# A ring of eight x buffers, relation weights under the aggregated rows, four bridge steps and no loops in a relational graph layer

## The chip, the cores and the metric

The kernel runs on one core of one Trainium2 chip. The metric is the device time of one launch in microseconds (us). Before the change it is 811.82 us (median of three runs, 810.17 to 816.81). The profile is that of one further execution.

## What is computed

A graph layer over 50,000 nodes with 256 features each and 12,500 edges of 8 relation types, with the edges sorted by destination. Every node's row is normalised and passed through a ReLU; every edge carries its source's row times the matrix of its type; the messages of one destination and type are averaged; the root product and the bias are added, and the ReLU of the sum is added to the input.

```python
h = jnp.maximum(_layernorm(x, axis=-1), 0.0)
# edge_index = [src, dst], seg = dst * 8 + edge_type
sums = jax.ops.segment_sum(h[src], seg, num_segments=n * r)
cnt  = jax.ops.segment_sum(ones, seg, num_segments=n * r)
mean = (sums / jnp.maximum(cnt, 1.0)[:, None]).reshape(n, r, fin)
out  = relu(jnp.einsum('nri,rio->no', mean, W) + h @ W_root + bias)
return x + out
```

## The kernel before

**Steps.** The 50,000 nodes are cut into 98 steps of 512 rows, 128 partitions by four rows. Every step loads its 512 KB of x (`xin`, one of four buffers, L414), takes mean and variance on VectorE (`bn`, L646), the root of the variance on ScalarE (L546), reciprocal and negated mean on VectorE (L655, L657), scale and ReLU on ScalarE (L562), transposes on TensorE (L1030), the copy out of PSUM on ScalarE (L572) and, where a product is split in two float parts, the remainder on VectorE (`hT_b`, L866), then the root product on TensorE (L1068), and ReLU plus input on VectorE into one of two `xout` buffers (L884). SP stores that buffer (L415). A step has two jobs of this kind, "pairs" 0 and 1.

**Kinds of step.** The steps' kinds carry the edge work beside the node work. SORT (steps 0 to 9) ranks the edges by type with TensorE products of one-hot rows; LINK (10 to 13) makes the weights of the means; MSG (14 to 40) has four more jobs a step, each 128 edges: their source rows are gathered by POOL (L492, `xg`), normalised, and multiplied by the matrix of their type out of `w_sb` (L1072), and SP stores the messages in DRAM (`msgs`, L418). BRIDGE (41 to 43) has node work alone, while the last messages reach DRAM and come back through POOL's gathers `mbuf` (L499). AGG (44 to 68) has four jobs a step that take a block of 127 edges, sum the messages by destination (L1087, with a selection matrix `smat` made by VectorE at L856 from a broadcast load that SP issues at L397), add the destination's own root product, and leave the rows in `orow` (L898). ROOT (69 to 97) has node work alone.

**Scatters.** After its last gather POOL scatters `orow` into the output, block by block (L532, 99 of them). Each waits until the steps whose rows it overwrites are stored: SP counts them in `rows_out` by its `relay` (L403), which waits for the store of the step before.

**Order on the queues.** Every engine runs its own program, and semaphores join them. SP does, for step s: wait until both pairs of s are finished; issue the x load of step s+4 into the buffer that has just come free (L414); issue the store of s (L415); in MSG the store of the messages, in AGG the `smat` load for s+2; wait for the store of s-1 (L403). VectorE does in step s: statistics of s+2 (this waits for x), the remainder of pair 1, finish of pair 0 (this waits for the store of s-2, since there are two `xout` buffers), scales of s+2, the remainder of the next step's pair 0, finish of pair 1. POOL gathers the source rows of the next edge step that uses the same slot of four: `next_in_slot(s)` adds four to s until it finds an edge step.

**Loops.** `run_steps` gives each engine a straight program for the first four steps of a kind and for its last ones, and a loop of four steps a turn between them: 4 turns in MSG (steps 18 to 33), 4 in AGG (48 to 63), 5 in ROOT (73 to 92). SORT, LINK and BRIDGE have none. Within a loop the counts that are waited for and the addresses are worked out in registers.

Of the kernel before, what the change touches and what calls it, by code (L numbers as in the profile page):

```python
# [12 lines left out]

P = 128
UNROLL = 4
DENSE, PAIRS = 4, 2
SLOTS = 4
EDGE = 4
# [28 lines left out]
class Plan:  # L47


    def __init__(self, n, f, e, r):  # L50
        self.N, self.F, self.E, self.R = n, f, e, r
        self.GROUP = P * DENSE
        self.STEPS = cdiv(n, self.GROUP)
        self.BLOCK = P - 1
        self.FULL = cdiv(e, self.BLOCK)
        self.BLOCKS = cdiv(self.FULL, EDGE) * EDGE
        self.TILES = cdiv((e + r * (P - 1)) // P, EDGE) * EDGE
        assert self.BLOCKS % SORT_BLOCKS == 0
        lengths = [self.BLOCKS // SORT_BLOCKS, 4, self.TILES // EDGE, 3, self.BLOCKS // EDGE]
        lengths.append(self.STEPS - sum(lengths))  # L60
        assert min(lengths) > 0

        self.first = [sum(lengths[:k]) for k in range(len(lengths) + 1)]

        self.split0 = [sum(n * self.splits(k) for k, n in enumerate(lengths[:kind])) for kind in range(len(lengths))]
        self.job0 = [sum(n * self.jobs_in(k) for k, n in enumerate(lengths[:kind])) for kind in range(len(lengths))]
# [23 lines left out]
class Step:  # L90


    def __init__(self, plan, base, turn=None):
        self.plan, self.base, self.turn = plan, base, turn
        self.slot = base % UNROLL
        self.kind = plan.kind(base)
        self.next_kind = plan.kind(base + 1)

# [53 lines left out]
        return Step(self.plan, self.base + k, self.turn)  # L152


def run_steps(eng, plan, body, ends=None):

    for a, b in zip(plan.first[:-1], plan.first[1:]):
        if b <= (ends or plan.STEPS):  # L160
            head = a + UNROLL
            turns = (min(b, plan.STEPS - 1) - UNROLL - head) // UNROLL
            if turns < 2:
                head, turns = b, 0
            for s in range(a, head):
                body(Step(plan, s))
            if turns:
                with eng.Fori(0, turns) as turn:
                    for c in range(UNROLL):
                        body(Step(plan, head + c, turn))  # L170
            for s in range(head + UNROLL * turns, b):
                body(Step(plan, s))


def build(nc, x, src, dst, etype, W, W_root, bias, out):
# [15 lines left out]
    with ctx:  # L191
# [12 lines left out]
        def sem(name):  # L204
            return ctx.enter_context(nc.semaphore(name))
# [2 lines left out]
        dsts = nc.dram_tensor("dsts", [BLOCKS, P], F32, kind="Internal").ap()  # L208


        w_sb = sb("w_sb", [P, KC * R * F])
        wr_sb = sb("wr_sb", [P, KC, F])

        wr_a = sb("wr_a", [P, KC, F], F32R)
# [12 lines left out]
        packs_i = sb("packs_i", [1, TEVEN // PACK], I32)  # L227
        need_i = sb("need_i", [1, 2, BLOCKS], I32)

        xin = [sb(f"xin{u}", [P, DENSE, F]) for u in range(UNROLL)]  # L230
        xout = [sb(f"xout{u}", [P, DENSE, F]) for u in range(2)]
        xg = [sb(f"xg{u}", [P, EDGE, F]) for u in range(UNROLL)]
        mbuf = [sb(f"mbuf{u}", [P, EDGE, F]) for u in range(UNROLL)]
# [9 lines left out]
        hT_a = [sb(f"hT_a{v}", [P, 2 * KC, P], F32R) for v in range(SLOTS)]  # L243
        hT_b = [sb(f"hT_b{v}", [P, 2 * KC, P], F32R) for v in range(2)]

        upper = pre("upper", [P, P])
        ones = pre("ones", [P, P])
        iota_i = pre("iota_i", [P, P], I32)
# [70 lines left out]
        s_types = sem("s_types")  # L319
        s_need = sem("s_need")  # L320
        s_eps = sem("s_eps")
        x_in = [sem(f"x_in{u}") for u in range(UNROLL)]
        x_out = [sem(f"x_out{u}") for u in range(UNROLL)]
        g_in = [sem(f"g_in{u}") for u in range(UNROLL)]
        m_in = [sem(f"m_in{u}") for u in range(UNROLL)]
# [39 lines left out]
        def _(sp):  # L365
# [16 lines left out]
                sp.dma_start(flat(xin[u]), node_rows(x, Step(pl, u))).then_inc(x_in[u], 16)  # L382
            for k in range(KC):
                sp.dma_start(wr_sb[:, k, :], W_root[k * P:(k + 1) * P, :]).then_inc(s_wr, 16)
            for u in range(2, UNROLL):
                sp.dma_start(flat(xin[u]), node_rows(x, Step(pl, u))).then_inc(x_in[u], 16)
            for k in range(KC):
                sp.dma_start(w_sb[:, k * R * F:(k + 1) * R * F].rearrange("p (r o) -> p r o", r=R),
# [16 lines left out]
            def body(st):  # L405
                u = st.slot
                pos = ORDERS.get(st.kind, ROWS_ONLY).index((1, None))
                sp.wait_ge(fin, st.job(pos, 1))
                last = st.turn is None and st.base == STEPS - 1
                if last:  # L410
                    relay(st.after(-1))
                if st.turn is not None or st.base + UNROLL < STEPS:

                    sp.dma_start(flat(xin[u]), node_rows(x, st.after(UNROLL))).then_inc(x_in[u], 16)  # L414
                sp.dma_start(node_rows(out, st), flat(xout[u % 2])).then_inc(x_out[u], 16)  # L415
                if st.kind == MSG:
                    sp.wait_ge(fin, st.last_job(1))
                    sp.dma_start(msgs[bass.ds(st.nth(EDGE * P), EDGE * P), :].rearrange("(k p) f -> p k f", k=EDGE),  # L418
                                 mbuf[u][:, :, :]).then_inc(m_out[u], 16)
                if st.turn is None and st.base == pl.first[BRIDGE]:  # L420
                    sp.wait_ge(s_dsts, 16)
                    for t in range(2):
                        spread_dst(Step(pl, AGG0 + t))
                if st.kind == AGG and (st.turn is not None or st.base + 2 < ROOT0):
                    sp.wait_ge(fin, st.last_job(1))
                    spread_dst(st.after(2))
                if not last and not (st.turn is None and st.base == 0):
                    relay(st.after(-1))

            run_steps(sp, pl, body)  # L430
            relay(Step(pl, STEPS - 1))


# [105 lines left out]
        def _(act):  # L539
# [9 lines left out]
            def norm(st, j):  # L549
# [9 lines left out]
                else:  # L559
                    for c in range(2):  # L560
                        t = 2 * pair + c
                        ins = nc.scalar.activation(h[v][:, c, :], xin[u][:, t, :], ACT.Relu,  # L562
                                                   scale=rstd[u][:, t:t + 1], bias=nmean[u][:, t:t + 1])
                ins.then_inc(normed, 1)

# [44 lines left out]
                norm(Step(pl, 0), j)  # L610
            act.wait_ge(s_wr, 16 * KC)
            nc.scalar.activation(wr_a[:, :, :], wr_sb[:, :, :], ACT.Copy).then_inc(wa_ready, 1)
            run_steps(act, pl, body)


        @block.vector
        def _(dve):
# [19 lines left out]
            def bn(st, pairs):  # L637

                u = st.slot
                for q in pairs:  # L640
                    if q == 0:
                        dve.wait_ge(x_in[u], st.use(16, 16))
                    if q == DENSE // 2:
                        dve.wait_ge(g_in[u], st.use(16 * EDGE, 16 * EDGE, EDGES))
                    rows2 = xin[u][:, 2 * q:2 * q + 2, :] if q < DENSE // 2 else xg[u][:, 2 * q - DENSE:2 * q - DENSE + 2, :]
                    ins = V.bn_stats(raw[st.slot % 2][:, 2 * q:2 * q + 2, :].rearrange("p t c -> p (t c)"),  # L646
                                     rows2.rearrange("p t f -> p f t"))
                if q == st.pairs() - 1:
# [226 lines left out]
            def finish(st, j):  # L875
# [3 lines left out]
                if pair is not None:  # L879
                    if pair == 0:  # L880
                        if not (st.turn is None and st.base < 2):
                            old = st.after(-2)
                            dve.wait_ge(x_out[old.slot], old.use(16, 16))
                    V.scalar_tensor_tensor(out=xout[u % 2][:, 2 * pair:2 * pair + 2, :], in0=psO[v][:, :, :],  # L884
                                           scalar=0.0, in1=xin[u][:, 2 * pair:2 * pair + 2, :],
                                           op0=ALU.max, op1=ALU.add).then_inc(fin, 1)
                elif st.kind == MSG:
                    if edge == 0:
# [64 lines left out]
                carry_values(c)  # L953
            dve.wait_ge(wa_ready, 1)
            V.tensor_tensor(wr_b[:, :, :], wr_sb[:, :, :], wr_a[:, :, :].bitcast(F32), ALU.subtract).then_inc(wb_ready, 1)
            run_steps(dve, pl, body)


        @block.tensor
        def _(pe):  # L960
# [148 lines left out]
                    for b in sort[SORT_BLOCKS // 2:]:  # L1109
                        permute(b)  # L1110

            run_steps(pe, pl, body)
            last = Step(pl, STEPS - 1)
            product(last, last.jobs()[-1], {})

# [20 lines left out]
```

## Time and profile before

| what | value |
|---|---|
| median of the runs | 811.82 us |
| profiled execution, device time | 814.31 us |
| its span | 812.5 us |
| PE, weight loads, VectorE, ScalarE, POOL busy | 91%, 84%, 81%, 67%, 60% |
| granted TensorE clock, mean | 0.986 |
| DMA traffic | 178.52 MB, mean 220 GB/s |
| x loads, stores of xout | 98 and 98, 512 KB each |
| gathers of x rows, gathers of messages, scatters | 208, 100, 99 |

The span counts from the first to the last event on the core. A transposed or plain matmul of 128x128 or 128x256 takes 274 to 381 ns on the page, but these overlap, so a busy PE isn't yet a PE at its limit: the steps' own pace must be read. L884 appears 196 times, twice a step, and its end of pair 1 is used below as the end of a step.

### The profile page before, as it was taken

What the parts mean: (1) busy time and instruction counts of PE and PEld (TensorE: products, weight loads), DVE (VectorE), ACT (ScalarE), POOL (GpSimd) and SP (SyncE); (2) the same over time, 40 slices, a digit from 0 to 9 for tenths busy, and PEclk for the clock granted to TensorE, in tenths of its full rate; (3) what the DMA queues carried; (4) which work ended last, traced back from release to release, by engine and by line L of the source; (5) the groups of instructions that cost most, each with busy time, mean ns of one, the idle gap of its engine ahead of it and who ended that gap; (6) DMA issues with size and microseconds to landing.
All of it is one profiled execution on the core that took longest, in us unless ns stands there. A gap on an engine that the chain in (4) does not pass through costs nothing.

```text
span 812.5 us, 18761 instructions
## 1 busy us (share of the span) xinstructions
PE 737.3 (91%) x5231; PEld 684.5 (84%) x5232; DVE 660.5 (81%) x1406; ACT 544.2 (67%) x1203; POOL 490.4 (60%) x540
## 2 busy tenths in 40 slices
PE   0399998999999999999799999999999998999891
PEld 0299997889999999989699999989899998888881
DVE  4888969998888888887688888888888887888880
ACT  0244444677788788878488877778777786776760
POOL 5599976334434444444667777777677775666421
PEclk9999999999999999999899999999999999999996
DMA  5133437676777767797877777777777678899861
GB/s 192 39 99 109 137 123 227 198 240 224 263 249 230 273 223 254 251 224 262 284 229 238 229 229 229 225 231 226 219 215 233 224 235 282 286 295 290 272 227 72
DMA packets 68462, 178.52 MB, mean 220 GB/s; under 512 B 10589, under 2 KB 27128, under 8 KB 68406
## 3 DMA queue, kind: packets, MB, share of 16 engines
q1 hardware_dynamic: 48870, 126.05, 48.0%
q0 software_dynamic: 19536, 51.79, 20.5%
q8 instruction: 27, 0.44, 0.2%
q14 instruction: 29, 0.24, 0.1%
HBM read 100.82 MB, written 78.56 MB: 221 GB/s over the span
## 4 chain that ended last, share of the span: by engine, by line
PE 69%; DMA 13%; DVE 11%; issue 3%; ACT 1%; SPq 1%; POOL 1%; DVEq 0%; POOLq 0%; ACTq 0%
PE psO L1068 24%; PE psT L1030 12%; PE psO L1072 10%; PE psO L1082 8%; DMA xin<-in_x_dram 6%; PE psR L987 5%; PE psO L1087 5%; PE psO L1053 3%; DMA smat<-dsts 3%; DMA xg<-in_x_dram,gidx 2%; DVE raw L646 2%; DVE hT_b L866 2%; DVE xout L884 2%; DMA out_dram<-xout 1%; PE psO L1076 1%
## 5 line engine op out<-in xcount | busy, mean ns | idle before, releaser
L492 POOL DMA_INDIRECT xg<-in_x_dram,gidx x208 | 197.8, 951 | 184.5 <-DVE xout L884 106.9
L562 ACT ACTIVATE h<-xin,nmean,rstd 128x256 f32<-128x256 f32 x392 | 212.3, 590 | 31.6 <-DVE nmean L657 30.8
L1030 PE MATMUL psT<-ident,h 128*128 128x128 f32 x1200 | 198.8, 274 | 2.0 <-ACT h L562 1.1
L572 ACT ACTIVATE hT_a<-psT 128x512 fp32r<-128x512 f32 (+1 forms) x278 | 142.5, 513 | 71.4 <-PE psT L1030 67.8
L1030 PEld LDWEIGHTS psT<-ident,h 128*128 128x128 f32 x1200 | 150.8, 142 | 26.0 <-ACT h L562 1.8
L866 DVE TENSOR_TENSOR hT_b<-psT,hT_a 128x512 fp32r<-128x512 f32 (+1 forms) x278 | 161.9, 582 | 6.2 <-ACT hT_a L572 5.2
L884 DVE SCALAR_TENSOR_TENSOR xout<-psO,xin 128x512 f32<-128x512 f32 x196 | 134.3, 685 | 39.0 <-PE psO L1068 36.4
L1068 PE MATMUL psO<-wr_a,hT_a 128*128 128x256 f32 x712 | 147.5, 329 | 0.0
L646 DVE BATCH_NORM_STATS2 raw<-xin 128x6 f32<-128x512 f32 x196 | 132.6, 696 | 18.2 <-DMA xin<-in_x_dram 18.0
L532 POOL DMA_INDIRECT out_dram<-orow,oidx x99 | 97.7, 986 | 74.5 <-issue 51.0
L1068 PE MATMUL psO<-wr_a,hT_b 128*128 128x256 f32 x712 | 116.8, 286 | 18.6 <-DVE hT_b L866 18.5
L557 ACT ACTIVATE h<-xg,nmean,rstd 128x256 f32<-128x256 f32 x208 | 122.8, 590 | 4.5 <-DVE nmean L657 4.5
L499 POOL DMA_INDIRECT mbuf<-msgs,midx x100 | 98.7, 987 | 32.6 <-issue 29.9
L1068 PEld LDWEIGHTS psO<-wr_a,hT_b 128*128 128x128 f32 x712 | 97.2, 190 | 23.0 <-DVE hT_b L866 22.7
L1068 PEld LDWEIGHTS psO<-wr_a,hT_a 128*128 128x128 f32 x712 | 110.5, 190 | 6.8
L1068 PE MATMUL psO<-wr_b,hT_a 128*128 128x256 f32 x712 | 113.2, 281 | 0.0
L1072 PE MATMUL psO<-w_sb,hT 128*128 x432 | 111.8, 381 | 0.0
L1068 PEld LDWEIGHTS psO<-wr_b,hT_a 128*128 128x128 f32 x712 | 97.2, 189 | 0.0
L572 ACT ACTIVATE hT<-psT 128x256 f32<-128x256 f32 (+1 forms) x126 | 52.1, 414 | 56.4 <-PE psT L1030 56.0
L485 POOL TENSOR_SCALAR lanes<-iota_f,coll 128x128 f32<-128x128 f32 x100 | 83.1, 852 | 9.7 <-DVE coll L737 9.7
L1072 PEld LDWEIGHTS psO<-w_sb,hT 128*128 128x128 f32 x432 | 73.6, 190 | 6.1
L646 DVE BATCH_NORM_STATS2 raw<-xg 128x6 f32<-128x512 f32 x104 | 72.1, 696 | 6.3 <-DMA xg<-in_x_dram,gidx 6.3
(185 smaller groups left out, 905.5 us busy)
## 6 DMA issues: line engine op xcount, KB each, us to landing
xin<-in_x_dram SPq DMA_DIRECT2D x98, 512.0 KB, 4.7
out_dram<-xout SPq DMA_DIRECT2D x98, 512.0 KB
msgs<-mbuf SPq DMA_DIRECT2D x27, 512.0 KB, 6.1
smat<-dsts SPq DMA_DIRECT2D x25, 256.0 KB, 5.3
xg<-in_x_dram,gidx POOLq DMA_INDIRECT x208
w_sb<-in_L_gnn_W_dram SPq DMA_DIRECT2D x2, 1024.0 KB, 10.2
mbuf<-msgs,midx POOLq DMA_INDIRECT x100
out_dram<-orow,oidx POOLq DMA_INDIRECT x99
```

Of the source, the lines that this page charges most:

```text
L492: nc.gpsimd.indirect_dma_start(out=xg[st.slot][:, k, :], out_offset=None, in_=x[:, :], in_offset=bass.IndirectOffsetOnAxis(ap=gidx[:, c:c ...
L499: nc.gpsimd.indirect_dma_start(out=mbuf[st.slot][:, k, :], out_offset=None, in_=msgs[:, :], in_offset=bass.IndirectOffsetOnAxis(ap=midx[:, ...
L532: nc.gpsimd.indirect_dma_start(out=out[:, :], out_offset=bass.IndirectOffsetOnAxis(ap=oidx[:, b:b + 1], axis=0), in_=orow[:, b, :], in_off ...
L557: ins = nc.scalar.activation(h[v][:, 0, :], xg[u][:, edge, :], ACT.Relu, scale=rstd[u][:, t:t + 1], bias=nmean[u][:, t:t + 1])
L562: ins = nc.scalar.activation(h[v][:, c, :], xin[u][:, t, :], ACT.Relu, scale=rstd[u][:, t:t + 1], bias=nmean[u][:, t:t + 1])
L572: nc.scalar.activation(into[v][:, 0:n, :], psT[v % 2][:, 0:n, :], ACT.Copy).then_inc(hT_ready, 1)
L646: ins = V.bn_stats(raw[st.slot % 2][:, 2 * q:2 * q + 2, :].rearrange("p t c -> p (t c)"), rows2.rearrange("p t f -> p f t"))
L866: V.tensor_tensor(hT_b[v % 2][:, 0:n, :], psT[v % 2][:, 0:n, :], hT_a[v][:, 0:n, :].bitcast(F32), ALU.subtract).then_inc(hb_ready, 1)
L884: V.scalar_tensor_tensor(out=xout[u % 2][:, 2 * pair:2 * pair + 2, :], in0=psO[v][:, :, :], scalar=0.0, in1=xin[u][:, 2 * pair:2 * pair + ...
L1030: ins = nc.tensor.transpose(psT[v % 2][:, t * KC + k, :], h[v][:, t, k * P:(k + 1) * P], ident[:, :])
L1068: ins = MM(psO[v][:, t, :], left[v % len(left)][:, t * KC + k, :], right[:, k, :], start=False, stop=(i == len(terms) - 1 and t == 1 and k ...
L1072: ins = MM(psO[v][:, 0, :], hT[v][:, k, :], w_sb[:, bass.ds(r * F + k * R * F, F)], start=(k == 0), stop=(k == KC - 1))
```

## The change

The ring of x buffers goes from four to eight, and SP loads x for step s+8 where it loaded it for s+4; before the first step it loads eight steps' x and not four. The room comes from `w_sb` (16 KB a partition), which is now allotted among the buffers of the early stages, under `orow`: its last reader is the last MSG step, the first writer of `orow` there the first AGG step. BRIDGE has four steps (41 to 44), so that AGG is 45 to 69 and ROOT 70 to 97; the sum is still 98. `run_steps` writes all 98 steps out, on all engines. The two `xout` buffers, POOL's program and SP's order within a step stay as they are.

```diff
-        lengths = [self.BLOCKS // SORT_BLOCKS, 4, self.TILES // EDGE, 3, self.BLOCKS // EDGE]
+        lengths = [self.BLOCKS // SORT_BLOCKS, 4, self.TILES // EDGE, 4, self.BLOCKS // EDGE]
...
+        self.xslot = base % XRING
+        self.x_landed = 16 * (base // XRING + 1)
...
-def run_steps(eng, plan, body, ends=None):
...
+def run_steps(plan, body):
+
+    for s in range(plan.STEPS):
+        body(Step(plan, s))
...
-        w_sb = sb("w_sb", [P, KC * R * F])
...
-        xin = [sb(f"xin{u}", [P, DENSE, F]) for u in range(UNROLL)]
+        xin = [sb(f"xin{u}", [P, DENSE, F]) for u in range(XRING)]
...
+        w_sb = pre("w_sb", [P, KC * R * F])
...
-            for u in range(2, UNROLL):
+            for u in range(2, XRING):
                 sp.dma_start(flat(xin[u]), node_rows(x, Step(pl, u))).then_inc(x_in[u], 16)
...
-                if st.turn is not None or st.base + UNROLL < STEPS:
-
-                    sp.dma_start(flat(xin[u]), node_rows(x, st.after(UNROLL))).then_inc(x_in[u], 16)
+                if st.base + XRING < STEPS:
+
+                    sp.dma_start(flat(xin[st.xslot]), node_rows(x, st.after(XRING))).then_inc(x_in[st.xslot], 16)
                 sp.dma_start(node_rows(out, st), flat(xout[u % 2])).then_inc(x_out[u], 16)
...
                     if q == 0:
-                        dve.wait_ge(x_in[u], st.use(16, 16))
+                        dve.wait_ge(x_in[st.xslot], st.x_landed)
```

Three places show what moves. The first is SP's queue ahead of step 0, before and then now.

```order
L382 DMA xin<-in_x_dram 128x1024 x2
L384 DMA wr_sb<-in_L_gnn_W_root_dram 128x256 x2
L386 DMA xin<-in_x_dram 128x1024 x2
L388 DMA w_sb<-in_L_gnn_W_dram 128x8x256 x2
L392 DMA dsts<-rowe 100x128
```

```order
L371 DMA xin<-in_x_dram 128x1024 x2
L373 DMA wr_sb<-in_L_gnn_W_root_dram 128x256 x2
L375 DMA xin<-in_x_dram 128x1024 x6
L377 DMA w_sb<-in_L_gnn_W_dram 128x8x256 x2
L381 DMA dsts<-rowe 100x128
```

Four more x loads stand ahead of the loads of `w_sb` and the store of `dsts`.

The second is POOL's queue from the end of MSG to the start of AGG, before and then now (`xg0` is the source rows' buffer of slot 0, `mbuf0` that of the messages).

```order
L492 DMA xg3<-in_x_dram,gidx 128x256 [waits fin]
L492 DMA xg3<-in_x_dram,gidx 128x256 x3
L492 DMA xg0<-in_x_dram,gidx 128x256 [waits fin]
L492 DMA xg0<-in_x_dram,gidx 128x256 x3
L499 DMA mbuf0<-msgs,midx 128x256 [waits m_out3,m_out2,m_out0,m_out1]
L499 DMA mbuf0<-msgs,midx 128x256 x3
```

```order
L481 DMA xg3<-in_x_dram,gidx 128x256 [waits fin]
L481 DMA xg3<-in_x_dram,gidx 128x256 x3
L481 DMA xg0<-in_x_dram,gidx 128x256 [waits fin]
L481 DMA xg0<-in_x_dram,gidx 128x256 x3
L488 DMA mbuf1<-msgs,midx 128x256 [waits m_out3,m_out2,m_out0,m_out1]
L488 DMA mbuf1<-msgs,midx 128x256 x3
```

The queue is the same, but the first AGG step uses slot 1 now (45) and not slot 0 (44): its source rows, `xg1`, are gathered three MSG steps earlier than the last gather, `xg0`, which was the one that the first AGG step needed.

The third is VectorE in ROOT, within the loop before, and now.

```order
L864 REGISTER_ALU
L44 REGISTER_ALU [waits hT_ready]
L866 TENSOR_TENSOR hT_b0<-psT0,hT_a0 128x512 [waits prods]
L884 SCALAR_TENSOR_TENSOR xout1<-psO3,xin1 128x512 [waits prods]
L642 REGISTER_ALU
L646 BN_STATS raw0<-xin0 128x6 [waits x_in0]
```

```order
L855 TENSOR_TENSOR hT_b0<-psT0,hT_a0 128x512 [waits prods,hT_ready]
L873 SCALAR_TENSOR_TENSOR xout1<-psO3,xin1 128x512 [waits prods]
L635 BN_STATS raw0<-xin4 128x6 [waits x_in4]
```

The register instructions are gone, and two waits stand on one instruction.

## Rows read from the trace of the kernel before

**Rows 1.** Busy time by stretch: bridge steps, most of AGG, ROOT.

```profile
core 0: us, PE busy (x) PEld busy (x) DVE busy (x) ACT busy (x) POOL busy (x), PEclk, DMA share, GB/s
380.85:402.25 21.40, 15.75 (x104) 14.85 (x103) 15.01 (x36) 10.61 (x23) 14.20 (x15) 0.84 0.86 281
409.12:655.85 246.73, 244.71 (x1874) 228.93 (x1873) 211.95 (x501) 194.48 (x457) 182.65 (x189) 1.00 0.74 226
655.85:795.35 139.50, 126.99 (x1000) 120.59 (x998) 114.92 (x230) 95.76 (x201) 74.74 (x76) 1.00 0.82 271
```

**Rows 2.** Waits of VectorE, whole span: us in total, times, longest us.

```profile
DVE raw L646 <- DMA xin<-in_x_dram: 18.0, 18, 1.9
DVE raw L646 <- DMA xg<-in_x_dram,gidx: 6.3, 2, 4.9
DVE smat L856 <- DMA smat<-dsts: 6.2, 14, 0.9
DVE xout L884 <- DMA out_dram<-xout: 1.2, 1, 1.2
```

**Rows 3.** VectorE's timeline in BRIDGE: start us, us, instruction, idle before.

```profile
380.16 0.69 DVE L884 SCALAR_TENSOR_TENSOR xout<-psO,xin 128x512 f32<-128x512 f32 x1
...
391.87 1.30 DVE L646 BATCH_NORM_STATS2 raw<-xg 128x6 f32<-128x512 f32 x2 [4.91 <-DMA xg<-in_x_dram,gidx]
```

**Rows 4.** POOL's timeline: first message gather; first and 89th scatter.

```profile
388.79 0.94 POOL L499 DMA_INDIRECT mbuf<-msgs,midx  x1 [2.42 <-DMA msgs<-mbuf]
...
629.78 1.02 POOL L532 DMA_INDIRECT out_dram<-orow,oidx  x1 [0.30 <-issue]
...
762.31 0.98 POOL L532 DMA_INDIRECT out_dram<-orow,oidx  x1 [0.30 <-issue]
```

**Rows 5.** VectorE's timeline in ROOT, pairs 1 but for 680.92.

```profile
655.16 0.69 DVE L884 SCALAR_TENSOR_TENSOR xout<-psO,xin 128x512 f32<-128x512 f32 x1 [0.50 <-PE psO L1068]
...
662.93 0.68 DVE L884 SCALAR_TENSOR_TENSOR xout<-psO,xin 128x512 f32<-128x512 f32 x1
...
666.84 0.68 DVE L884 SCALAR_TENSOR_TENSOR xout<-psO,xin 128x512 f32<-128x512 f32 x1
...
671.32 0.68 DVE L884 SCALAR_TENSOR_TENSOR xout<-psO,xin 128x512 f32<-128x512 f32 x1
...
680.92 0.69 DVE L884 SCALAR_TENSOR_TENSOR xout<-psO,xin 128x512 f32<-128x512 f32 x1 [1.17 <-DMA out_dram<-xout]
...
682.52 0.68 DVE L884 SCALAR_TENSOR_TENSOR xout<-psO,xin 128x512 f32<-128x512 f32 x1
```

**Rows 6.** SP's waits from 700 to 765 us, and its store's line (duration ns min/median/max).

```profile
SPq L414 <- DVE xout L884: 36.2, 14, 2.9
SPq L403 <- DMA out_dram<-xout: 12.7, 11, 2.0
...
L415 SPq DMA_DIRECT2D out_dram<-xout x98: 332/356/1801, 48.9 to 795.5; - x98
```

**Rows 7.** The chain that ended last, pieces in ROOT: start us, us.

```profile
672.40 8.49 DMA out_dram<-xout
...
697.46 5.57 DMA xin<-in_x_dram
...
795.46 2.61 DMA out_dram<-xout
```

**Rows 8.** VectorE's timeline in AGG: pairs 1 of steps 47, 48 and 49.

```profile
438.68 0.68 DVE L884 SCALAR_TENSOR_TENSOR xout<-psO,xin 128x512 f32<-128x512 f32 x1
...
448.75 0.67 DVE L884 SCALAR_TENSOR_TENSOR xout<-psO,xin 128x512 f32<-128x512 f32 x1
...
459.05 0.68 DVE L884 SCALAR_TENSOR_TENSOR xout<-psO,xin 128x512 f32<-128x512 f32 x1
```

**Rows 9.** Busy time by stretch (columns of rows 1): most of MSG.

```profile
170.00:340.00 170.00, 170.00 (x1159) 155.86 (x1159) 141.82 (x282) 137.09 (x299) 74.78 (x80) 1.00 0.73 245
```

**Rows 10.** The page's row on instruction DMA: packets, MB, share.

```profile
q8 instruction: 27, 0.44, 0.2%
```

More of the change, by code:

```diff
@@ L15 @@
 UNROLL = 4
+XRING = 8
 DENSE, PAIRS = 4, 2
@@ L152, in after @@
         return Step(self.plan, self.base + k, self.turn)
-def run_steps(eng, plan, body, ends=None):
[L159 to L172, printed above, removed]
+def run_steps(plan, body):
+    for s in range(plan.STEPS):
+        body(Step(plan, s))
 def build(nc, x, src, dst, etype, W, W_root, bias, out):
@@ L321, in build @@
         s_eps = sem("s_eps")
-        x_in = [sem(f"x_in{u}") for u in range(UNROLL)]
+        x_in = [sem(f"x_in{u}") for u in range(XRING)]
         x_out = [sem(f"x_out{u}") for u in range(UNROLL)]
@@ L428, in body @@
                     relay(st.after(-1))
-            run_steps(sp, pl, body)
+            run_steps(pl, body)
             relay(Step(pl, STEPS - 1))
@@ L561, in norm @@
                         t = 2 * pair + c
-                        ins = nc.scalar.activation(h[v][:, c, :], xin[u][:, t, :], ACT.Relu,
+                        ins = nc.scalar.activation(h[v][:, c, :], xin[st.xslot][:, t, :], ACT.Relu,
                                                    scale=rstd[u][:, t:t + 1], bias=nmean[u][:, t:t + 1])
@@ L612, in _ @@
             nc.scalar.activation(wr_a[:, :, :], wr_sb[:, :, :], ACT.Copy).then_inc(wa_ready, 1)
-            run_steps(act, pl, body)
+            run_steps(pl, body)
         @block.vector
@@ L641, in bn @@
                     if q == 0:
-                        dve.wait_ge(x_in[u], st.use(16, 16))
+                        dve.wait_ge(x_in[st.xslot], st.x_landed)
                     if q == DENSE // 2:
                         dve.wait_ge(g_in[u], st.use(16 * EDGE, 16 * EDGE, EDGES))
-                    rows2 = xin[u][:, 2 * q:2 * q + 2, :] if q < DENSE // 2 else xg[u][:, 2 * q - DENSE:2 * q - DENSE + 2, :]
+                    rows2 = xin[st.xslot][:, 2 * q:2 * q + 2, :] if q < DENSE // 2 else xg[u][:, 2 * q - DENSE:2 * q - DENSE + 2, :]
                     ins = V.bn_stats(raw[st.slot % 2][:, 2 * q:2 * q + 2, :].rearrange("p t c -> p (t c)"),
@@ L884, in finish @@
                     V.scalar_tensor_tensor(out=xout[u % 2][:, 2 * pair:2 * pair + 2, :], in0=psO[v][:, :, :],
-                                           scalar=0.0, in1=xin[u][:, 2 * pair:2 * pair + 2, :],
+                                           scalar=0.0, in1=xin[st.xslot][:, 2 * pair:2 * pair + 2, :],
                                            op0=ALU.max, op1=ALU.add).then_inc(fin, 1)
@@ L955, in _ @@
             V.tensor_tensor(wr_b[:, :, :], wr_sb[:, :, :], wr_a[:, :, :].bitcast(F32), ALU.subtract).then_inc(wb_ready, 1)
-            run_steps(dve, pl, body)
+            run_steps(pl, body)
         @block.tensor
@@ L1110, in body @@
                         permute(b)
-            run_steps(pe, pl, body)
+            run_steps(pl, body)
             last = Step(pl, STEPS - 1)
```

## The prediction, as it was put on record

> **What bounds the kernel now.** I read the busy time by stretch first. Over most of MSG TensorE is busy in all of 170 us [rows 9], so there the kernel goes at TensorE's pace, and a ring of x buffers can't help. In AGG it is busy for 244.71 of 246.73 us, in ROOT for only 126.99 of 139.50, and in the three BRIDGE steps for 15.75 of 21.40 [rows 1]. The idle time is in ROOT and BRIDGE, and so is what the change can win.
>
> The waits of VectorE name the causes [rows 2]: 18.0 us in 18 waits for x loads, 6.3 us in two waits for gathered source rows, 6.2 us in 14 for the selection matrix's load, and a single one of 1.2 us for a store of `xout`. TensorE then stands for VectorE's `hT_b`. The timelines say where these are. The long wait for source rows, 4.91 us, ends at 391.87, in BRIDGE [rows 3]. The x waits are all in ROOT: the load of x for s+4 is issued at the end of step s and its statistics are due two steps later, and one such load took 5.57 us to land [rows 7].
>
> The pace of a step that waits for nothing is read from the ends of pair 1 in ROOT: 662.93 to 666.84, 3.91 us [rows 5]. I use 3.95, since most of the ROOT steps before stood in the loop. ROOT's first step also holds the end of AGG: from 655.16 to 662.93, 7.77 us. The other 28 took (139.5 - 7.8) / 28 = 4.70 us each.
>
> **BRIDGE.** Before, three steps take 21.40 us [rows 1]. The last gather of source rows before the messages' was for the first AGG step itself, and VectorE waited 4.91 us for it in the step between [rows 3]; TensorE stood still, and the granted clock of the stretch is 0.84 [rows 1], so part of it ran at the lower of the two levels, 1.2 GHz. Now the first AGG step is 45, in slot 1, and its rows are gathered after step 37 and not after step 40: this wait goes. The clock should then stay at 2.4 GHz. What is late next? The messages: the first gather of them was issued at 388.79 after a wait of 2.42 us for their stores [rows 4]. MSG's last step ended at 380.85, and four steps at 3.95 or more put the start of AGG at 396.7 or later, some 8 us behind that issue; four gathers and their landing fit in. The fourth step itself is a ROOT step that has moved. At the pace worked out below, 4.4 us, four steps take 17.6: 3.8 us less for one step more. The ends are 15.8 us (3.95 a step, 5.6 less) and 18.8 (4.70 a step, 2.6 less).
>
> **ROOT, the x waits.** VectorE looks at x two steps ahead, so a load now has six steps and not two from its issue to its use. At 3.95 us a step that is over 23 us, against 5.57 for a load [rows 7]. The 18.0 us of x waits go. Also, the loads of the last eight steps are now issued before them and not beside the last four.
>
> **ROOT, what is late next.** There are still two `xout` buffers. Pair 0 of step s+2 can't be finished until the store of s has landed. The one place that shows this wait gives its price [rows 5, 7]: the step ended at 671.32 + 0.68 = 672.00, its store was issued at 672.40 and landed 8.49 us later, VectorE finished pair 0 at 680.92 and pair 1 at 682.52 + 0.68 = 683.20. So two steps took 11.20 us, which is L + 2.7, where L is the store's time to landing, and a step (L + 2.7) / 2. With L under 5.2 TensorE's 3.95 holds; over it the store does. How long is L in ROOT? From 700 to 765 us SP issued 14 times, a step of 4.64 us, and when the next store had been issued (0.36 us) it waited for the one before 11 times, 12.7 us in all, 1.15 each [rows 6]. So L is about 4.64 + 0.36 + 1.15 = 6.1 us. Before, this was hidden: the x load issued just ahead of the store was waited for as well, and four VectorE operations of the statistics and scales stood behind it. L = 6.1 gives 4.4 us a step. The nearest bounds are a store with nothing beside it, 2.61 us, and the 8.49 [rows 7]; the first means TensorE's pace of 3.95.
>
> Twenty of the 28 steps have an x load beside their store (70 to 89), the first of them being the one of 7.8 us. In the last eight nothing is loaded, L falls towards 2.61, and TensorE sets the pace. ROOT is then 7.8 + 19 x 4.4 + 8 x 3.95 = 123.0 us, 16.5 less than 139.5. The ends: TensorE's pace throughout, 7.8 + 27 x 3.95 = 114.4 (25.1 less); and the old pace of 4.70 for 19 steps, 7.8 + 89.3 + 31.6 = 128.7 (10.8 less).
>
> The scatters must keep up. The 89th was issued at 762.31, the first at 629.78 [rows 4], 1.51 us each, beginning 26 us before ROOT. At that rate 99 of them end about 122 us into ROOT: just with the 123. If ROOT got much shorter than that, POOL's queue would be late next, by several us.
>
> **AGG.** A straight step takes 448.75 - 438.68 = 10.07 us, the first loop step 459.05 - 448.75 = 10.30 [rows 8], and the mean of 24 steps is 246.73 / 24 = 10.28 [rows 1]. If all went at the straight pace, 24 x 0.21 = 5.0 us would be won. But the selection matrix's load comes late 14 times, 6.2 us [rows 2], and that wait doesn't come from the loop's registers: with it alone nothing is won. I take 3, a little over the middle, since a register instruction less on SP also issues that load earlier.
>
> **The rest.** In MSG TensorE has no gap, loops included [rows 9]: nothing. `w_sb` and the four further x loads are 4 MB behind the first loads on SP's queue, over in about 15 us at the 281 GB/s of BRIDGE [rows 1]; the matrices are needed first in step 14. The x of steps 0 and 1 and the root matrices stay ahead of them. Nothing. The longer programs are fetched by a queue that moved 27 packets [rows 10], and the stretch of rows 9, which begins and ends in straight programs, shows no gap for it: nothing, from 0 to 2 us lost.
>
> What the rows show of the loops is that TensorE is busy all through four turns of MSG [rows 9]. The Trainium skill (Runtime: NRT & Kernel Launch, Instruction fetch mechanics) says that a taken branch whose target lies outside the two pages held must fetch it before going on. By that rule 13 turns would each have lost a fetch, some 2 us by the floor of a DMA in SBUF — State Buffer, an estimate of 26 us more to win and a time near 763. The trace doesn't bear this out for TensorE.
>
> **The sum.** 3.8 + 16.5 + 3 = 23.3 us less. The profiled execution took 814.31 us, 2.5 over the median, and would take 791.0; from the median of 811.82 it is 788.5, which I predict.
>
> **Rivals.**
> 1. *The store isn't late.* With the x loads spread over time, L stays under 5.2. For it: in MSG and AGG no wait for a store is seen. Against: 6.1 in ROOT, from 11 waits. Then 25.1 + 5.6 + 3 = 33.7 less, 778, and the scatters may take 2 or 3 of it back. Chance 0.22.
> 2. *DMA throughput is the bound.* ROOT moved 271 GB/s at a DMA share of 0.82 [rows 1]; a faster pace raises it, L grows with it, and the pace stays at 4.70. Then 10.8 + 2.6 + 0 to 3 less: 797. Chance 0.16.
> 3. *Loops cost everywhere.* If the 0.23 us of the first loop step in AGG were lost in all 52 loop steps, 12 us would be won for 3: 779.5. Rows 9 speak against it. The rule of the Trainium skill on branches points the same way. Chance 0.05.
> 4. *Slower.* The store wait takes the place of the x wait and is dearer: with x loads, stores and scatters together L stays near the 8.49 seen once. The pace is then 5.6 us: ROOT 7.8 + 19 x 5.6 + 31.6 = 145.8, BRIDGE 22.4, together 7.3 more, and with 3 from AGG 816. It decides from L = 8.2, where 23 steps at 5.4 eat up what the last eight and AGG give; over 1% slower needs L of about 8.9. Chance 0.04.
> 5. *The ring does nothing*, because SP issues its loads late, behind its wait for the store of the step before. It would need a delay of 18 us in place of the 1.15 seen: 805 by the bridge and AGG alone. Chance 0.03.
>
> The forecast has 0.50. Its own range is 783 to 794 (L from 5.6 to 6.6, AGG from 0 to 5). The range that holds the time 8 times in 10 takes in rivals 1, 2 and 3: from 811.8 - 35.7 = 776 (all ends low) to 811.8 - 13.4 = 798 (all high), with a little for the fetches 775 to 800. A change of 1%, 8 us, is about what can be told from none. Faster by more: 0.92. Within 1%: 0.05. Slower: 0.03.
>
> **What would show it.** In VectorE's waits of the changed kernel the line for `xin` is gone and one for `out_dram<-xout` has come, with 5 to 15 us in ten or more waits; if that line is absent, rival 1 holds. The gather wait of 4.91 is gone, and the granted clock of BRIDGE is 1.00. ROOT takes 123 us, its last eight steps 3.95 each. AGG steps take 10.1 to 10.2. The last scatter follows the last step as before; if POOL still scatters back to back at the end, the scatters bound ROOT. The forecast is wrong if x is still waited for, if ROOT's pace is over 4.7, or if TensorE shows gaps with no releaser in the straight programs.

## The result, and the profile after

The changed kernel takes 802.59 us (median of four runs, 800.99 to 802.79), the kernel before in the same comparison 812.32. The ratio is 0.9881, with a 95% interval from 0.9845 to 0.9918. The interval lies below one, so the kernel is faster, but by 1.2% and not by the 2.9% of the prediction, and it is 2.6 us over the top of the range. The profiled execution took 802.79 us, its span is 801.0.

Busy time by stretch in the profile of the changed kernel (BRIDGE with its four steps, the last 24 AGG steps, ROOT with its 28), against [rows 1]:

```profile
core 0: us, PE busy (x) PEld busy (x) DVE busy (x) ACT busy (x) POOL busy (x), PEclk, DMA share, GB/s
379.34:400.93 21.59, 18.82 (x146) 17.46 (x145) 18.90 (x44) 14.63 (x31) 13.74 (x15) 1.00 0.91 310
409.13:654.67 245.54, 243.74 (x1872) 229.34 (x1871) 212.29 (x500) 194.16 (x457) 182.32 (x189) 1.00 0.74 228
654.67:783.81 129.14, 125.17 (x966) 116.86 (x964) 109.70 (x222) 90.27 (x194) 74.08 (x76) 1.00 0.80 269
```

The granted clock of BRIDGE is 1.00 now, where it was 0.84. The stages, read from the ends of pair 1, add up to the difference of the spans:

| us | before | predicted | after | change |
|---|---|---|---|---|
| to the end of MSG (step 40) | 380.85 | same | 379.34 | -1.5 |
| BRIDGE, 3 and then 4 steps | 21.40 | 17.6 | 21.59 | +0.2 |
| first AGG step, to its pair 1 | 6.87 | same | 8.20 | +1.3 |
| 24 AGG steps | 246.73 | 243.7 | 245.54 | -1.2 |
| ROOT, 29 and then 28 steps | 139.50 | 123.0 | 129.14 | -10.4 |
| end of the last step | 795.35 | | 783.81 | -11.5 |

Behind the last step both spans go on for 17.2 us, with the last scatters in them. The prediction took 23.3 us off, and the profiles differ by 11.5. The missing 11.8 us are, to the rounding, 6.1 in ROOT, 4.0 in BRIDGE, 1.3 in the first AGG step and 1.8 in the other 24, less the 1.5 us that were won before BRIDGE without having been forecast.

VectorE's waits for DMAs in the loaded part (us in total, times, longest), against [rows 2]:

```profile
DVE xout L873 <- DMA out_dram<-xout: 14.6, 19, 1.6
...
DVE smat L845 <- DMA smat<-dsts: 5.2, 11, 0.8
DVE raw L635 <- DMA xg<-in_x_dram,gidx: 1.1, 1, 1.1
```

The line of 18.0 us for `xin` is gone, the 6.3 for gathered rows have become 1.1, and the wait for the store, 1.2 us before, is 14.6 in 19 places, of which 11.1 us in 16 places lie in ROOT and the rest in BRIDGE and the first AGG step. The store is what most of the chain in ROOT consists of now. Its pieces from 690 to 715 us (start us, us, what), as far as they hold two rounds:

```profile
685.51 6.66 DMA out_dram<-xout
...
692.27 0.69 DVE xout L873
...
693.76 0.69 DVE xout L873
694.46 0.02 issue
694.47 0.33 SPq L403
694.80 0.04 issue
694.85 6.62 DMA out_dram<-xout
...
701.56 0.69 DVE xout L873
...
703.05 0.69 DVE xout L873
...
704.14 6.58 DMA out_dram<-xout
```

A reader sees a closed loop over two steps. The store is issued at 694.85 and lands 6.62 us later; VectorE starts the finish of pair 0 at 701.56 and that of pair 1 at 703.05; then SP issues the x load (L403) and at 704.14 the next store. The loop takes 704.14 - 694.85 = 9.29 us, 4.65 a step, and 6.62 of them are the store's landing.

### The profile page after: what moved, and what is told of

Read it like the earlier page. It is cut to its first block, busy times and chain, and to the rows that moved or that the text cites. A ratio compares the mean times of both kernels' runs of the same rounds, so it can differ in the third digit from the quotient of the medians.

```text
span 801.0 us, 16960 instructions
## 1 busy us (share of the span) xinstructions
PE 736.5 (92%) x5231; PEld 682.9 (85%) x5231; DVE 662.3 (83%) x1406; ACT 541.3 (68%) x1203; POOL 488.2 (61%) x540
## 4 chain that ended last, share of the span: by engine, by line
PE 67%; DMA 15%; DVE 11%; issue 3%; ACT 1%; SPq 1%; POOL 1%; DVEq 0%; POOLq 0%; ACTq 0%
PE psO L1057 23%; PE psT L1019 12%; PE psO L1061 10%; DMA out_dram<-xout 10%; PE psO L1071 8%; PE psR L976 5%; PE psO L1076 5%; PE psO L1042 3%; DVE xout L873 3%; DMA smat<-dsts 3%; DVE raw L635 2%; DVE hT_b L855 1%; DMA xg<-in_x_dram,gidx 1%; PE psO L1065 1%; ACT h L551 1%
## 5 line engine op out<-in xcount | busy, mean ns | idle before, releaser
L1019 PE MATMUL psT<-ident,h 128*128 128x128 f32 x1200 | 197.7, 273 | 2.0 <-ACT h L551 1.1
L1019 PEld LDWEIGHTS psT<-ident,h 128*128 128x128 f32 x1200 | 149.8, 141 | 25.4 <-ACT h L551 1.8
L1057 PE MATMUL psO<-wr_a,hT_a 128*128 128x256 f32 x712 | 147.1, 329 | 0.0
L546 ACT ACTIVATE h<-xg,nmean,rstd 128x256 f32<-128x256 f32 x208 | 122.9, 591 | 4.5 <-DVE nmean L646 4.5
L1057 PE MATMUL psO<-wr_a,hT_b 128*128 128x256 f32 x712 | 117.4, 286 | 6.9 <-DVE hT_b L855 5.5
L1057 PEld LDWEIGHTS psO<-wr_a,hT_a 128*128 128x128 f32 x712 | 110.2, 190 | 6.4
L1057 PE MATMUL psO<-wr_b,hT_a 128*128 128x256 f32 x712 | 112.8, 280 | 0.0
L1057 PEld LDWEIGHTS psO<-wr_a,hT_b 128*128 128x128 f32 x712 | 96.4, 189 | 13.2 <-DVE hT_b L855 12.9
L1057 PEld LDWEIGHTS psO<-wr_b,hT_a 128*128 128x128 f32 x712 | 96.8, 188 | 0.0
L1042 PE MATMUL psO<-bias_rows,ones 128*128 128x512 bf16 x196 | 74.5, 380 | 0.0
```

What stands on the lines that cost most here:

```text
L546: ins = nc.scalar.activation(h[v][:, 0, :], xg[u][:, edge, :], ACT.Relu, scale=rstd[u][:, t:t + 1], bias=nmean[u][:, t:t + 1])
L1019: ins = nc.tensor.transpose(psT[v % 2][:, t * KC + k, :], h[v][:, t, k * P:(k + 1) * P], ident[:, :])
L1042: MM(psO[v][:, :, :], ones3[:, :], bias_rows[:, :].rearrange("p (a f) -> p a f", a=1).broadcast_to([P, 2, F]), start=True, stop=False, ski ...
L1057: ins = MM(psO[v][:, t, :], left[v % len(left)][:, t * KC + k, :], right[:, k, :], start=False, stop=(i == len(terms) - 1 and t == 1 and k ...
```

## The experiments

The stages of all profiled executions, in us. "To MSG's end" counts from the end of step 0. The time is the median of a kernel's runs, the stages are those of its one profiled execution. Mostly the two are within 1.3 us of each other, but the execution of "three BRIDGE steps" took 801.0 us, 3.4 less than its median, that of "ring of four, four BRIDGE steps" 808.4, 1.8 more, and that of "before" 2.0 more.

| kernel | time | to MSG's end | BRIDGE (steps) | first AGG | 24 AGG | ROOT (steps) |
|---|---|---|---|---|---|---|
| before | 812.3 | 332.3 | 21.4 (3) | 6.9 | 246.7 | 139.5 (29) |
| changed | 802.6 | 331.8 | 21.6 (4) | 8.2 | 245.5 | 129.1 (28) |
| four xout buffers | 788.5 | 332.6 | 19.5 (4) | 6.4 | 243.5 | 118.7 (28) |
| store first | 785.3 | 331.3 | 19.5 (4) | 6.6 | 241.6 | 118.8 (28) |
| no scatters | 777.1 | 332.1 | 22.4 (4) | 6.7 | 244.4 | 118.9 (28) |
| straight alone | 807.7 | 330.6 | 20.9 (3) | 6.8 | 242.0 | 138.3 (29) |
| ring of four, store first | 806.3 | 332.0 | 19.2 (3) | 6.4 | 240.3 | 141.2 (29) |
| three BRIDGE steps | 804.5 | 331.3 | 20.4 (3) | 6.6 | 243.1 | 132.7 (29) |
| ring of four, four BRIDGE steps | 806.5 | 330.6 | 22.2 (4) | 7.8 | 246.2 | 133.7 (28) |
| all buffers | 784.7 | 331.5 | 19.5 (4) | 6.4 | 241.6 | 118.8 (28) |
| store first, three BRIDGE steps | 788.2 | 331.5 | 19.7 (3) | 6.9 | 240.3 | 122.9 (29) |
| no bias in ROOT | 780.7 | 331.5 | 19.5 (4) | 6.7 | 242.6 | 112.4 (28) |

### Four xout buffers

```diff
-XRING = 8
+XRING = 6
-        xout = [sb(f"xout{u}", [P, DENSE, F]) for u in range(2)]
+        xout = [sb(f"xout{u}", [P, DENSE, F]) for u in range(4)]
-                            old = st.after(-2)
+                            old = st.after(-4)
```

> The changed kernel with four xout buffers and a ring of six x buffers (so that both fit); everything else as it is. Theory A, the landing of the store: a step in ROOT waits for one of only two xout buffers, so with four of them the 14.6 us of VectorE's waits for the store go, ROOT falls from 129.1 us to about 115 (3.95 a step), BRIDGE from 21.6 to 16 or 17, and the time to 784 to 788. Theory B, DMA throughput: the 16 DMA engines are the bound in ROOT and BRIDGE whatever the buffers; the wait only moves (to the scatters, or to SP's own wait for the store of the step before), ROOT stays at 126 to 129 and the time at 799 to 803.

Measured: 788.53 us, ratio 0.9707 (0.9682 to 0.9733). BRIDGE, most of AGG and ROOT:

```profile
381.60:401.08 19.48, 18.11 (x145) 17.15 (x144) 18.71 (x43) 14.52 (x31) 12.36 (x14) 1.00 0.96 329
407.49:650.94 243.45, 242.63 (x1874) 229.12 (x1873) 211.70 (x501) 194.54 (x457) 181.53 (x192) 1.00 0.74 231
650.94:769.68 118.74, 118.01 (x966) 115.37 (x964) 110.16 (x221) 96.42 (x194) 74.23 (x76) 1.00 0.88 301
```

ROOT fell by 10.4 us, with nearly the same bytes at 301 GB/s and not 269. The store takes as long to land as in the changed kernel, but nobody waits for it. These are the median times to landing, at the end of each row, for the part of ROOT that still loads x (in the changed kernel from 660 to 745 us of its span, with four `xout` buffers from 655 to 745):

```profile
xin<-in_x_dram SPq DMA_DIRECT2D x18, 512.0 KB, 5.7
out_dram<-xout SPq DMA_DIRECT2D x18, 512.0 KB, 6.7
...
xin<-in_x_dram SPq DMA_DIRECT2D x21, 512.0 KB, 5.6
out_dram<-xout SPq DMA_DIRECT2D x21, 512.0 KB, 6.7
```

Theory B, throughput as the bound, is out. Two terms stayed over what I expected: ROOT stopped at 118.7 and not at 115, since from step 73 on each step but the last takes 4.14 us, and BRIDGE took 19.5 and not 16 or 17.

### The store ahead of the x load

```diff
+                sp.dma_start(node_rows(out, st), flat(xout[u % 2])).then_inc(x_out[u], 16)
                 if st.base + XRING < STEPS:
                     sp.dma_start(flat(xin[st.xslot]), node_rows(x, st.after(XRING))).then_inc(x_in[st.xslot], 16)
-                sp.dma_start(node_rows(out, st), flat(xout[u % 2])).then_inc(x_out[u], 16)
```

> The changed kernel with SP issuing a step's store ahead of the x load for s+8, and not behind it. Theory A: x lands after 5.7 us and the store issued 0.4 us later after 6.7, so the store should land some 1 us sooner and be issued 0.4 us sooner; two steps take L + 2.3 with L about 5.8, 4.05 a step, ROOT about 119 us, time 790 to 794. The x load then lands later, which costs nothing with six steps ahead. Theory B: the same bytes through the same engines, ROOT stays within 2 us of 129 and the time at 801 to 804.

Measured: 785.30 us, ratio 0.9676 (0.9651 to 0.9702), the fastest of the kernels that leave nothing out but for all buffers below, which ties with it. The median times to landing over the whole kernel, at the end of each row, are first those of the changed kernel:

```profile
xin<-in_x_dram SPq DMA_DIRECT2D x98, 512.0 KB, 4.6
out_dram<-xout SPq DMA_DIRECT2D x98, 512.0 KB, 5.5
...
smat<-dsts SPq DMA_DIRECT2D x25, 256.0 KB, 5.4
```

and then those with the store first:

```profile
xin<-in_x_dram SPq DMA_DIRECT2D x98, 512.0 KB, 5.7
out_dram<-xout SPq DMA_DIRECT2D x98, 512.0 KB, 3.2
smat<-dsts SPq DMA_DIRECT2D x25, 256.0 KB, 4.4
```

The store lands 2.3 us sooner and not 1, the x load 1.1 later, which with six steps ahead nobody notices; the selection matrix's load comes 1.0 us sooner too. In ROOT the store's median fell by 2.3 us as well, from 6.7 to 4.4, but the x load's only rose from 5.7 to 5.9. Behind the start, VectorE waits for a DMA once in this kernel, for 0.3 us, and that the matrix is in time gives 3.9 us in AGG beside the 10.4 in ROOT. The mechanism was expected, but its size was twice what I wrote, and the time is 4.7 us under the lower end of what I expected.

The chain in ROOT is now TensorE alone (start us, us, what; L1019 transposes, L1042 bias, L1057 products):

```profile
705.90 0.44 PE psT L1019 x4
706.33 0.21 PE psO L1042
706.55 1.43 PE psO L1057 x12
707.98 0.44 PE psT L1019 x4
```

From one pair's transposes to the next one's it is 707.98 - 705.90 = 2.08 us, 4.14 a step within rounding.

### No scatters

The 99 scatters are left out, so the rows that have edges keep the node steps' result.

```diff
-                nc.gpsimd.indirect_dma_start(
-                    out=out[:, :], out_offset=bass.IndirectOffsetOnAxis(ap=oidx[:, b:b + 1], axis=0), ...
```

> The changed kernel without POOL's 99 scatters (the rows with edges keep what the node steps stored). Both theories have L fall, as 13 MB are gone: to about 5 us, ROOT at 4.0 a step or 114 to 117 us, and 2 to 4 us off the tail, time 782 to 788. If L stays over 6 without them, the x load and the store themselves make it, and ROOT stays over 125 us.

Measured: 777.06 us, ratio 0.9569 (0.9546 to 0.9592). ROOT took 118.94 us at 218 GB/s, by the first row. The second, of VectorE's waits, has four waits for a store left in the whole kernel, two of them in ROOT with 1.3 us, and the third gives the store's median time to landing, at its end, in ROOT from 655 to 745 us:

```profile
653.65:772.59 118.94, 118.22 (x966) 115.49 (x964) 110.05 (x222) 94.43 (x194) 0.00 (x0) 1.00 0.69 218
...
DVE xout L860 <- DMA out_dram<-xout: 4.1, 4, 1.7
...
out_dram<-xout SPq DMA_DIRECT2D x21, 512.0 KB, 5.3
```

So the scatters are a part of what makes the store late in ROOT: 5.3 us to landing without them, 6.7 with them. BRIDGE has no scatters and stays at 22.4, so there they aren't the cause. The time is lower than I expected because the kernel's end no longer holds the last scatters: 3.0 us from the end of the last step to the end of the span, where it was 17.2.

### The loops alone

The kernel before with `run_steps` writing out all steps, and nothing else.

> The kernel before with all loops written out and nothing else. My forecast gave the loops 3 us in AGG and nothing elsewhere: 809. The traces of before and after suggest 1 us at the start and 0.5 in MSG, and AGG steps of 10.23 against 10.28, 1.2 us: 809 to 810. The rival that loops cost 0.23 us in each of 52 loop steps gives 800.

Measured: 807.66 us, ratio 0.9952 (0.9927 to 0.9977), about 4 us. In this execution 24 AGG steps took 242.0 us, 4.8 less than with loops, with only 1.5 us of waits for the selection matrix in three places; ROOT kept its 19.2 us of x waits. Those 4.8 us are almost the 4.7 by which the waits for the selection matrix fell, from 6.2. The 3 us of the prediction are inside the interval, the 12 of the rival aren't.

### Ring of four, store first

```diff
+                sp.dma_start(node_rows(out, st), flat(xout[u % 2])).then_inc(x_out[u], 16)
                 if st.turn is not None or st.base + UNROLL < STEPS:
                     sp.dma_start(flat(xin[u]), node_rows(x, st.after(UNROLL))).then_inc(x_in[u], 16)
-                sp.dma_start(node_rows(out, st), flat(xout[u % 2])).then_inc(x_out[u], 16)
```

(with the steps written out)

> The kernel before with all loops written out and, beside that, the store issued ahead of the x load, which still has only two steps ahead (ring of four). If the ring of eight has a worth of its own, the x load is the late one here: it is issued 0.36 us later and lands some 0.4 us later than before, two steps take Lx + 4.6 with Lx near 5.9, 5.2 a step, ROOT 142 to 150 us against 138.3 with the loops written out alone, time 811 to 820. If the order on SP's queue is all that counts and the ring nothing, this kernel goes at the pace of the ring of eight with the store first, ROOT near 123, time 790 to 793.

Measured: 806.26 us, ratio 0.9933 (0.9911 to 0.9956). VectorE's wait for x is back:

```profile
DVE raw L631 <- DMA xin<-in_x_dram: 24.1, 23, 2.1
```

ROOT took 141.2 us, 2.9 more than with x first, and AGG and BRIDGE gave back a little more, so the time is 1.4 us under that of the loops alone, where I had expected 3 to 12 over it; the two intervals overlap. With two steps ahead x is waited for in either order, 19.2 us when its load goes first and 24.1 when it goes second, and the order alone doesn't bring ROOT near the 122.9 us that it takes below with the ring of eight, the store first and as many steps.

### Three BRIDGE steps, and four with the small ring

```diff
-        lengths = [self.BLOCKS // SORT_BLOCKS, 4, self.TILES // EDGE, 4, self.BLOCKS // EDGE]
+        lengths = [self.BLOCKS // SORT_BLOCKS, 4, self.TILES // EDGE, 3, self.BLOCKS // EDGE]
```

> The changed kernel with three BRIDGE steps again (AGG 44 to 68, ROOT 69 to 97). With four, BRIDGE and the first AGG step to its pair 1 took 29.8 us, with three and the small ring 28.3. I expect the wait for gathered rows (4.8 us) back, BRIDGE at about 22, and ROOT one step of 4.6 longer: 2 to 4 us slower than the changed kernel, 804 to 807. If the fourth step is worth nothing, 802 to 803.

Measured: 804.45 us, ratio 0.9917 (0.9889 to 0.9944). The next is the reverse of it, four steps with the ring of four:

> The kernel before with all loops written out and four BRIDGE steps, ring of four. The wait for gathered rows goes, one step of about 4.7 moves out of ROOT: 3 to 4 us less than with the loops written out alone (807.7), 803 to 805. The x waits of 19 us stay. If ring and bridge both matter little, this is as fast as the changed kernel.

Measured: 806.52 us, ratio 0.9939 (0.9915 to 0.9963). By the medians the fourth BRIDGE step is worth 1 to 2 us in both pairs (804.5 to 802.6, 807.7 to 806.5), by the ratios 3 and 1; the first is what I expected or a little less, the second less than the 3 to 4 that I expected. The intervals overlap in both pairs, so the gain is no more than likely. The same holds for the ring of eight alone, with x first: 3.2 us by the medians (807.7 to 804.5), 2.8 by the ratios, and the intervals overlap.

### All buffers

The store first, four `xout` buffers, a ring of five, and three selection matrices, each load one step earlier.

```diff
-XRING = 8
+XRING = 5
-        smat = [sb(f"smat{u}", [P, EDGE, P]) for u in range(2)]
+        smat = [sb(f"smat{u}", [P, EDGE, P]) for u in range(3)]
-                    spread_dst(st.after(2))
+                    spread_dst(st.after(3))
```

> The changed kernel with the store first, four xout buffers, a ring of five x buffers and three selection matrices (their loads a step earlier). With the store first ROOT went at 4.14 us a step and AGG at 10.07, and VectorE waited for no DMA at all. So the further buffers should change nothing: 784 to 787. If 4.14 were still the pace of some transfer, it would fall towards 3.9 and the time to 779.

Measured: 784.66 us, ratio 0.9673 (0.9639 to 0.9707), the same as the store first alone within their intervals. Once DMAs are hardly waited for (0.3 us in all there, 0.4 here), a buffer more is worth nothing that shows.

### Store first, three BRIDGE steps

> The changed kernel with the store first and three BRIDGE steps. With four and the store first BRIDGE took 19.5 us and its last two steps 5.36 each, which is VectorE's own work (four statistics operations and not two); with three and the ring of four, store first, it took 19.2, and one step of ROOT more costs 4.14. So I expect 3.5 to 4.5 us slower than the store first with four: 788 to 790. If the early gather of the first AGG step's rows is worth nothing with the store first, 785.

Measured: 788.23 us, ratio 0.9740 (0.9695 to 0.9786) against 0.9676: 3 us by the medians and 5 by the ratios, with intervals that just overlap. The kernel before took 807.9 us in this comparison and 811.9 in that of the store first, so the ratios are the fairer measure. ROOT has one step of 4.14 more (122.9 for 118.8), and BRIDGE takes as long with three steps as with four (19.7 and 19.5), since it holds the wait for gathered rows again, 4.0 us. The 24 AGG steps were 1.3 us shorter here, which takes a part of that back. So with the store first the stages say that the fourth step is worth about what was expected.

### No bias in ROOT

The store first, and ROOT's pairs without the bias product.

```diff
+                    bare = st.kind == ROOT
+                    if not bare:
                         MM(psO[v][:, :, :], ones3[:, :], bias_rows[:, :]...)
```

> The changed kernel with the store first and without the bias product of ROOT's 56 pairs (these rows of the output lack the bias). If the pace of 4.14 us is TensorE's, whose pair is 0.44 for transposes, 0.22 for the bias and 1.41 for the products, it falls by up to 0.44 a step until VectorE's own work, some 3.9 to 4.0 us, takes over: ROOT 113 to 115 and not 118.8, time 779 to 782. If it is the DMA's pace, nothing changes and the time stays at 785.

Measured: 780.73 us (median of two runs), ratio 0.9648 (0.9589 to 0.9707) against 0.9676, which by itself doesn't tell the two kernels apart. The stages do: ROOT fell from 118.8 to 112.4 us, its full steps from 4.14 to 3.9. The ends of pair 1, the second and the fourth of these rows of VectorE's timeline, stand 3.91 us apart; the last row is the busy time of 100 us of ROOT (columns of rows 1):

```profile
702.14 0.68 DVE L873 SCALAR_TENSOR_TENSOR xout<-psO,xin 128x512 f32<-128x512 f32 x1
703.63 0.68 DVE L873 SCALAR_TENSOR_TENSOR xout<-psO,xin 128x512 f32<-128x512 f32 x1
706.06 0.68 DVE L873 SCALAR_TENSOR_TENSOR xout<-psO,xin 128x512 f32<-128x512 f32 x1
707.54 0.68 DVE L873 SCALAR_TENSOR_TENSOR xout<-psO,xin 128x512 f32<-128x512 f32 x1
...
655.00:755.00 100.00, 99.59 (x818) 96.15 (x817) 98.62 (x205) 82.66 (x180) 68.17 (x70) 1.00 0.91 319
```

So 4.14 was TensorE's pace: nothing but its work was taken away. The 3.91 that is left would be VectorE's, which is busy for 98.62 of these 100 us; but TensorE is still busy for 99.59, and that it is VectorE was not tried.

## Why the prediction was wrong

**Right.** The x waits went and the store's wait came in their place, through two `xout` buffers and the formula (L + 2.7) / 2: with L = 6.6 it gives 4.65, which is the pace of the 19 steps (88.3 us). The wait was 14.6 us in 19 places, at the upper end of the prediction's "5 to 15 us in ten or more waits". The wait for the first AGG step's gathered rows went, the clock of BRIDGE is 1.00, the last scatter isn't late, and the longer programs cost nothing that shows. The ring does its work: with the store out of the way, and three BRIDGE steps in both kernels, it takes the ratio from 0.9933 to 0.9740, some 16 us (18 by the medians, 806.3 and 788.2, against kernels before of 811.0 and 807.9).

**The step that failed first: L = 6.1 in ROOT.** It was read from a kernel that went at 4.64 us a step with x waits, from SP's 11 waits and a mean pace; in the changed kernel it is 6.6 to 6.8 in the chain, with a median of 6.7. Each 0.5 us of L costs 0.25 in each of 19 steps, 4.7 us. Why the reading was too low is open: with the loops written out and nothing else, which keeps the x waits, the store's median in ROOT is 6.5 already, so it isn't the change alone that lengthened it. With an L of 6.6 the pace hardly moved: the steps before the last eight, without the first, took 4.82 us before (20 of them, 96.4) and take 4.65 now, since x and store had been late by nearly the same amount. Of ROOT's 10.4 us, 4.8 are the step that went to BRIDGE, 3.3 the pace of the 19 others, and 2.3 the last eight, all of which now have no x load beside them (35.4 before, 33.1 now).

**The second: TensorE's 3.95.** It was taken from two ends of pair 1 that stood 3.91 apart [rows 5], but that was VectorE catching up on pairs that TensorE had finished. TensorE itself went at 4.14 us a step in the same stretch of the same trace; it began the transposes of two pairs, one step apart, at

```profile
662.33 0.60 PE L1030 MATMUL psT<-ident,h 128*128 128x128 f32 x4
...
666.47 0.60 PE L1030 MATMUL psT<-ident,h 128*128 128x128 f32 x4
```

The steady pace is 4.14, as the run without the bias showed, and as it could have been summed from the pairs of the chain: 0.44 for transposes, 0.22 for the bias and 1.41 for products. With it the last eight steps take 32.7 us, as they do in the kernels where the store isn't late, and not 31.6; the changed kernel needed 33.1, because one of them (5.53 us) still waited for a store. It also lifts rival 1's ROOT from 114.4 to the 118.7 to 118.9 that four runs gave.

**The third: BRIDGE at 17.6.** It took 21.6. Its last two steps make the statistics for AGG steps, four operations on VectorE and not two, so that each takes 5.36 us with all transfers in time, and VectorE is busy for nearly all of it. With the store first the busy time of the third BRIDGE step is (columns of rows 1)

```profile
388.49:393.85 5.36, 5.07 (x42) 4.79 (x41) 5.27 (x14) 3.42 (x8) 3.95 (x5) 1.00 0.86 330
```

So 19.5 us is the floor, which four kernels reached. I had given BRIDGE steps the pace of ROOT steps. The other 2.1 us are waits for stores, which took 7.98 and 8.10 us to land there, at 310 GB/s and with the message gathers beside them, which POOL issued from 387.92 us on; which of these transfers makes the stores late there was not tried. VectorE waited for the second store in the first AGG step, which took 1.3 us more than before. These are two pieces of the chain and a row of VectorE's timeline:

```profile
384.61 7.98 DMA out_dram<-xout
...
395.50 8.10 DMA out_dram<-xout
...
403.70 0.69 DVE L873 SCALAR_TENSOR_TENSOR xout<-psO,xin 128x512 f32<-128x512 f32 x1 [1.63 <-DMA out_dram<-xout]
```

**The fourth: AGG.** 1.2 us and not 3, since the selection matrix was still late 11 times, 5.2 us in all, against 14 and 6.2 before. With the loops alone gone the gain there was 4.8. The profiles say what the term is made of. Where VectorE never waited for the matrix and BRIDGE had three steps, the 24 steps took 240.3 us in two kernels. In all seven kernels where it waited for 1.5 us or more they took that and the wait, to within 0.4 us; only three kernels with the store first, four BRIDGE steps and 1.2 us of waits or less lie 1.0 to 1.3 us over this sum, for no reason that I know. These are the waits with the loops written out, with three and then with four BRIDGE steps, the ring of four in both:

```profile
DVE smat L841 <- DMA smat<-dsts: 1.5, 3, 1.1
...
DVE smat L841 <- DMA smat<-dsts: 6.2, 12, 1.7
```

The stages are 242.0 and 246.2 us. That of the changed kernel is 245.5, with a wait of 5.2. The kernel before, with its loops, fits the same sum: 246.7 less its wait of 6.2 is 240.5. So the loops' register instructions cost next to nothing in AGG by themselves, and the 3 us of the prediction could come only from the matrix being less late. What makes it late in one kernel and not in another wasn't tried; with the store first it is in time. At the other end the start and MSG gave 1.5 us where I had none.

**The rivals.** Rival 2 had the right time for ROOT (128.7, measured 129.1) and the wrong cause: it named throughput as the bound, and four buffers moved nearly the same bytes in 118.7 us. Nor did L grow with the throughput: its median in ROOT is 6.7 us both there and in the changed kernel, at 301 and 269 GB/s. What it depends on is what runs beside it: 5.3 without the scatters, 4.4 ahead of the x load. Rival 1, an L under 5.2, came about with the store first, at TensorE's true pace. Rival 3, loops at 0.23 us each, fell with the loops alone, 4 us; so did the term of 26 us by the rule of the Trainium skill (Runtime: NRT & Kernel Launch, Instruction fetch mechanics), which no run here bears out. Rivals 4 and 5 didn't come about: the changed kernel is faster, and no x load is waited for.

The range was too narrow at the top: its end took 18.8 us for BRIDGE and 31.6 for the last eight steps, both from the pace of other work, and had no place for the first AGG step.

## What to carry to other kernels

When a wait for one of two transfers is removed, look at what the other one still had to spare, measured on the rows where it is nearest to being late; if it is a few tenths of a microsecond, deepen both rings, or give the one that stays short the first place in the queue. Here one line, the store ahead of a load that has six steps of time, was worth 17 us (0.9676 against 0.9881), about 1.7 times what the ring, the bridge step and the straight programs gave together. Take the pace of an engine from many of its own steps that wait for nothing, or sum it from its instructions; another engine's may be that of catching up. And give a stage's last steps the work that they do for the next stage.

## What the runs showed of the hardware

Two transfers of 512 KB issued some 0.4 us apart on the same queue don't share alike. By the medians over the kernel the x load takes 4.6 us to land when it goes first and 5.7 when second, the store 5.5 when second and 3.2 when first: the order moves the store by 2.3 us and the load by 1.1. In ROOT, with the scatters beside them, it moves the store by 2.3 us too (6.7 to 4.4) and the load by 0.2 (5.7 to 5.9). The Trainium skill (DMA: Bandwidth & Descriptors, Two DMAs through the same engine are not ordered) says that the descriptors of one queue of one DMA engine start in order and are pipelined. These landings agree with that order, and no run here shows why the two gains differ.
